# One sent row per token and expert, and a down projection in 512-column products, in a transformer layer with experts

**Profiler page.** How to read it: one execution, slowest core, us unless ns; L and a number is a source line. 1 busy time by engine, 2 the same in 40 slices (tenths; PEclk the granted TensorE clock), 3 DMA queues, 4 the chain that set the end, 5 groups by cost and what they waited for, 6 DMA issues and landing times.

```text
span 654.1 us, 10833 instructions
## 1 busy us (share of the span) xinstructions
PE 519.2 (79%) x3406; PEld 287.6 (44%) x3406; DVE 324.8 (50%) x939; ACT 364.7 (56%) x563; POOL 223.0 (34%) x423
## 2 busy tenths in 40 slices
PE   1678899979999899999894791686857789999840
PEld 1563233333333333333332250375846677777730
DVE  6884657635713274234666444467293333333315
ACT  3355788937998799978583472151421244444410
POOL 5401101011010211024122115632647378777740
PEclk9786998979999999999698786798879699999965
DMA  8999900000000000014100202210111223232229
GB/s 225 278 277 268 242 3 1 2 1 1 1 1 1 2 1 1 1 33 111 56 23 23 77 23 90 77 30 23 62 38 58 76 89 97 87 97 83 82 87 338
DMA packets 48969, 50.12 MB, mean 77 GB/s; under 512 B 7128, under 2 KB 46648, under 8 KB 48920
## 3 DMA queue, kind: packets, MB, share of 16 engines
q1 hardware_dynamic: 45512, 40.08, 22.7%
q0 software_dynamic: 3408, 9.39, 3.8%
HBM read 19.94 MB, written 29.53 MB: 76 GB/s over the span
## 4 chain that ended last, share of the span: by engine, by line
PE 56%; DVE 17%; issue 9%; POOL 7%; ACT 5%; DMA 3%; SPq 1%; ACTq 0%; DVEq 0%; POOLq 0%
PE ps L1446 18%; PE ps L1426 12%; PE ps L1626 5%; PE ps L1410 5%; ACT prob L687 4%; PE ps L1652 3%; PE ps L1566 2%; POOL rows_by_expert L556 2%; PE ps L1455 2%; POOL pair_out L632 2%; PE ps L1638 2%; DVE qk L957 1%; PE ps L1376 1%; DMA yfin<-pair_out 1%; PE ps L1474 1%
## 5 line engine op out<-in xcount | busy, mean ns | idle before, releaser
L687 ACT ACTIVATE prob<-ps 128x1024 f32<-128x1024 f32 (+3 forms) x320 | 262.6, 919 | 103.1 <-PE ps L1426 101.9
L1446 PE MATMUL ps<-prob,v_sb 128*32 128x512 f32 (+3 forms) x1280 | 161.3, 579 | 26.9 <-POOL prob L530 17.3
L1426 PE MATMUL ps<-qk 50*128 50x512 f32 (+3 forms) x640 | 122.1, 448 | 7.9 <-ACT prob L687 4.8
L530 POOL TENSOR_SCALAR_AFFINE_SELECT prob<-prob 128x512 f32<-128x512 f32 x64 | 41.1, 644 | 247.2 <-ACT prob L687 247.1
L1426 PEld LDWEIGHTS ps<-qk 50*128 50x128 f32 x640 | 54.6, 197 | 90.4 <-ACT prob L687 66.4
L957 DVE CAST qk<-ps 128x512 fp32r<-128x512 f32 (+1 forms) x48 | 33.1, 690 | 68.8 <-PE ps L1410 68.7
L1446 PEld LDWEIGHTS ps<-prob,v_sb 128*32 128x32 f32 x1280 | 25.9, 111 | 74.4 <-issue 28.9
L1307 DVE SCALAR_TENSOR_TENSOR hid<-sil,meta_w,ps 128x176 f32<-128x176 f32 x39 | 15.5, 397 | 71.2 <-issue 64.8
L632 POOL DMA_INDIRECT pair_out<-yo,meta_i x39 | 41.8, 1071 | 18.4 <-POOL meta_i L622 10.0
L537 POOL TENSOR_TENSOR w_lo<-stage,w_hi 128x704 fp32r<-128x704 f32 (+1 forms) x16 | 23.9, 1494 | 63.2 <-DVE w_hi L1053 63.2
L1410 PE MATMUL ps<-ident,stack 128*128 128x128 f32 x192 | 33.5, 300 | 10.5 <-DVE qk L957 8.5
(11 more groups left out here) (215 smaller groups left out, 905.8 us busy)
## 6 DMA issues: line engine op xcount, KB each, us to landing
rows_by_expert<-pads SPq DMA_DIRECT2D x9, 1957.5 KB, 24.5
xg<-rows_by_expert SPq DMA_DIRECT2D x39, 130.5 KB, 2.1
yfin<-pair_out SPq DMA_DIRECT2D x8, 512.0 KB, 7.4
stage<-in_w SPq DMA_DIRECT2D x8, 352.0 KB
x_sb<-in_x SPq DMA_DIRECT2D x4, 512.0 KB, 6.7
res<-in_x SPq DMA_DIRECT2D x4, 512.0 KB, 3.6
out<-y_sb SPq DMA_DIRECT2D x4, 512.0 KB, 5.2
stage<-in_w SPq DMA_DIRECT2D x8, 176.0 KB
```

The source lines that it names most:

```text
L530: nc.gpsimd.affine_select(out=t, in_=t, compare_op=ALU.is_ge, fill=0.0, base=0, pattern=[[0, HPG], [1, P]], channel_multiplier=-1).then_in ...
L687: nc.scalar.activation(prob[:, u % NPB, 2 * hf:2 * hf + 2, c0:CH], ps[:, b:b + 2, c0:CH], ACT.Exp, scale=SCALE).then_inc(exp_done, 1)
L1426: ins = M(ps[:, 2 * (n % NSB) + h, c0:CH], qk[rows, par, PAIRS, kt * P:(kt + 1) * P], qk[rows, par, hf, j * CH + c0:(j + 1) * CH], start=T ...
L1446: ins = M(ps[VW * h:VW * (h + 1), O_BANK, c0:CH], v_sb[:, kt, :], prob[:, u % NPB, h, c0:CH], start=(kt == 0), stop=(u == LAST_OF[j]), ski ...
```

**Old kernel.**

| | before |
|---|---|
| median of 3 runs | 658.2 us |
| the profiled execution, its own time | 656.02 us |
| its span in the profile | 654.1 us |
| TensorE matmul busy | 519.2 us (79%) |
| VectorE busy | 324.8 us (50%) |
| ScalarE busy | 364.7 us (56%) |
| GpSimd busy | 223.0 us (34%) |
| chain that ended last | PE 56%, DVE 17%, issue 9%, POOL 7%, ACT 5%, DMA 3% |

**Reference program.**

```python
x = x + attention(layernorm(x))          # (1, 2048, 256)
xf = layernorm(x)
scores = sigmoid(xf @ w_router)          # (2048, 8)
top_vals, top_idx = top_k(scores, 2)
top_vals = top_vals / sum(top_vals)
for e in range(8):
    he = silu(xf @ w1[e]) * (xf @ w3[e])         # 176 wide
    out = out + combine[:, e:e + 1] * (he @ w2[e])
shared = silu(xf @ ws1) * (xf @ ws3) @ ws2       # 352 wide
return x + out + shared
```

**Modification.** The row shrinks from 261 to 258 values: 256 values, an integer place in `pair_out`, one weight. The chunk buffer holds the rows twice, once for each expert; GpSimd (chunks 0 and 1) or ScalarE (2 and 3) copies the values. `unpack` goes away; weight and place are read straight from the loaded tile. The empty places of the lists get their own numbers in a second pass over DRAM. `w2_hi` and `w2_lo` stand beside each other, so that one product of 512 columns does both; the two halves are added afterwards by ScalarE (copy) and VectorE (sum). The steps after attention use two PSUM banks in turn instead of one. The order of steps, weight pieces and sends is written anew: 9 weight pieces come before the end of attention, not 11; 3 of them are waited for before the shared expert; 4 low parts are done by VectorE. Some waits that others cover are dropped.

```diff
-EXPERT, WEIGHT, TOKEN = D, D + 2, D + 4
-ROW = D + 5
+ID, WEIGHT = D, D + 1
+ROW = D + 2
...
-EARLY_PIECES = len(PIECES)
+SHARED_PIECES, EARLY_PIECES, POOL_PIECES = KD + 1, 9, 15
...
+        def bank_of(use):
+
+            after_attention = use - X_LAST - len(ORDER) + uses(AFTER)
+            return O_BANK if after_attention > 1 and after_attention % 2 == 0 else X_BANK
...
+            def second_copy(j):
+
+                pool.wait_ge(x2_ready, j + 1)
+                nc.gpsimd.tensor_copy(xs_of[j][:, 1, :, 0:D], xs_of[j][:, 0, :, 0:D]).then_inc(copied_pool, 1)
...
             for u in range(NU):
                 if on_diagonal(u):
                     mask(NKV - 1, u)
                 for n in LOW_PIECES.get(u, ()):
+                    if n == 5:
+                        send_rows(0, 0)
+                        send_rows(0, 1)
+                        second_copy(1)
+                    if n == 4:
+                        second_copy(0)
                     low_piece(n)
...
-                if u == 23:
-                    send_rows(0, 0)
-                    send_rows(0, 1)
...
-            def unpack(i):
...
-                link(nc.gpsimd.tensor_scalar(one, xg[:, b, EXPERT:WEIGHT], te[:, 0, i:i + 1], 1.0, ALU.is_equal, ALU.mult))
-                nc.gpsimd.tensor_scalar(to, xg[:, b, TOKEN:ROW], dumps[:, i % NYO:i % NYO + 1], 0.0, ALU.min, ALU.add)
-                link(nc.gpsimd.tensor_tensor(scaled, one, xg[:, b, WEIGHT:TOKEN], ALU.mult))
...
+            for i in range(TILES):
+                pool.wait_ge(yo_ready, i + 1)
+                nc.gpsimd.indirect_dma_start(
+                    out=pair_d, out_offset=bass.IndirectOffsetOnAxis(ap=xg[:, i % NXG, ID:ID + 1].bitcast(I32), axis=0),
+                    in_=yo[:, i % NYO, :], in_offset=None).then_inc(landed[i % NYO], 16)
...
-                nc.scalar.copy(yo[:, i % NYO, :], ps[:, 4 + i % 2, 0:D]).then_inc(yo_ready, 1)
+                nc.scalar.copy(yl[:, i % 2, :], ps[:, 4 + i % 2, D:2 * D]).then_inc(yl_ready, 1)
...
+            def tile_out(i):
+                if i >= NYO:
+                    dve.wait_ge(landed[i % NYO], 16 * (i // NYO))
+                dve.wait_ge(yl_ready, i + 1)
+                V.tensor_tensor(yo[:, i % NYO, :], ps[:, 4 + i % 2, 0:D], yl[:, i % 2, :], ALU.add).then_inc(yo_ready, 1)
...
             choose(1)
-            high_piece(9)
-            high_piece(10)
+            place(1)
             row_stats(2, LN)
-            place(1)
             scale_x2(2)
+            high_piece(8)
...
-                n = 0
-                for a, w in ((ht_hi, w2_hi), (ht_hi, w2_lo), (ht_lo, w2_hi)):
-                    for h in range(2):
-                        ins = M(ps[:, 4 + i % 2, 0:D], a[0:FH, i % 2, h, :],
-                                w[0:FH, h, bass.ds(e, 1), :].rearrange("p e d -> p (e d)"), start=(n == 0),
-                                stop=(n == 5))
-                        n += 1
+                for h in range(2):
+                    M(ps[:, 4 + i % 2, :], ht_hi[0:FH, i % 2, h, :],
+                      w2_parts[0:FH, h, bass.ds(e, 1), :, :].rearrange("p e c d -> p (e c d)"), start=(h == 0),
+                      stop=False, skip_group_check=True)
+                for h in range(2):
+                    ins = M(ps[:, 4 + i % 2, 0:D], ht_lo[0:FH, i % 2, h, :],
+                            w2_parts[0:FH, h, bass.ds(e, 1), 0, :].rearrange("p e d -> p (e d)"), start=False,
+                            stop=(h == 1), skip_group_check=True)
...
             for i in range(TILES + 2):
                 if i < TILES:
-                    expert[i] = nc.tensor.value_load(tile_e[0:1, i:i + 1], min_val=0, max_val=E - 1)
                     tile_up(i, expert[i])
                 if 1 <= i <= TILES:
                     tile_turn_hidden(i - 1)
                 if i + 2 < TILES:
                     tile_turn(i + 2)
+                    expert.append(expert_of(i + 2))
                 if i >= 2:
                     tile_down(i - 2, expert[i - 2])
```

More of the change, by code:

```diff
@@ L108 @@
 ORDER = [v for u in sorted(LAST_GROUP) for v in LAST_GROUP[u]] + [v for u in sorted(AFTER) for v in AFTER[u]]
-DOWN_PIECE_AT = {n: n - 1 for n in range(1, 1 + len(PIECES) - EARLY_PIECES)}
-EXP_AT = {23: 0, 33: 1}
-EXP_AFTER = {2: 2, 6: 3}
+LATE_PIECE_AT = {1: 9, 2: 10, 3: 11, 4: 12, 5: 13, 6: 14, 8: 15, 9: 16, 11: 17, 12: 18}
+EXP_AT = {19: 0, 31: 1}
+EXP_AFTER = {1: 2, 6: 3}
 LOW_PIECES = {3: range(0, 3), 11: range(3, 5), 23: range(5, EARLY_PIECES)}
@@ L192, in build @@
         hid_lo = sb("hid_lo", [P, 2, CH], F32R)
+        tail = ExitStack()
+        xs_3 = sb("xs_3", [P, 2, TPC, ROW], F32, tail)
+        tail.close()
         xt_hi = sb("xt_hi", [P, 2, KD, P], F32R)
@@ L198, in build @@
         last = ExitStack()
+        sb("hold_xs_3", [P, 2 * TPC * ROW - 8 * P * KD], F32, last)
         yT_hi = sb("yT_hi", [P, KD, CH], F32R, last)
@@ L201, in build @@
         res = sb("res", [P, TPC, D], F32, last)
-        xs = sb("xs", [P, 2, TPC, ROW], F32, last)
+        xs_0 = sb("xs_0", [P, 2, TPC, ROW], F32, last)
         cmp_ = sb("cmp_", [P, 2, TPC, E, E], F32, last)
+        xs_1 = sb("xs_1", [P, 2, TPC, ROW], F32, last)
         last.close()
@@ L241, in build @@
         pads = sb("pads", [P, 1, ROW], F32, prep)
+        pad_ids = sb("pad_ids", [P, ROWS // P, 1], I32, prep)
         prep.close()
+        over_x2 = ExitStack()
+        yfin = sb("yfin", [P, NC, 2, TPC, D], F32, over_x2)
+        over_x2.close()
+        x2T = sb("x2T", [P, NC, 2, KD, CH], F32R)
         w13_hi = sb("w13_hi", [P, KD, E, UP], F32R)
@@ L251, in build @@
         stage = sb("stage", [P, NST, PIECE_COLS], F32)
[L252 to L256, removed]
+        x2T_hi, x2T_lo = ([x2T[:, NC - 1 - j, h] for j in range(NC)] for h in range(2))
         ps = ctx.enter_context(nc.psum_tensor("ps", [P, 8, CH], F32))
@@ L304, in build @@
         ids_ready = sem("ids_ready")
+        zeroed = sem("zeroed")
+        copied_pool = sem("copied_pool")
+        copied_act = sem("copied_act")
         padded = sem("padded")
-        sent = sem("sent")
+        sent = [sem(f"sent{j}") for j in range(NC)]
         h1_ready = sem("h1_ready")
@@ L396, in _ @@
                 sp.dma_start(rows_d[b * PADS * P:(b + 1) * PADS * P, :].rearrange("(k p) c -> p k c", p=P),
-                             pads[:].broadcast_to([P, PADS, ROW])).then_inc(padded, 16)
+                             pads[:].broadcast_to([P, PADS, ROW])).then_inc(zeroed, 16)
+            sp.wait_ge(zeroed, 16 * (ROWS // (PADS * P)))
+            for b in range(ROWS // (PADS * P)):
+                sp.dma_start(rows_d[b * PADS * P:(b + 1) * PADS * P, ID:ID + 1].rearrange("(k p) c -> p k c", p=P),
+                             pad_ids[:, b * PADS:(b + 1) * PADS, :].bitcast(F32),
+                             allow_slow_non_contiguous=True).then_inc(padded, 16)
             sp.wait_ge(s_ready, 2 * NU * (NKV - 1))
@@ L430, in _ @@
             sp.wait_ge(rows_ready, 1)
-            sp.wait_ge(sent, 16 * 2 * NT)
+            for j in range(NC):
+                sp.wait_ge(sent[j], 16 * 2 * TPC)
             for i in range(TILES):
@@ L545, in number_rows @@
             def number_rows(j):
-                if j >= 2:
-                    pool.wait_ge(sent, 16 * 2 * TPC * (j - 1))
-                else:
+                if j == 2:
+                    pool.wait_ge(sent[0], 16 * 2 * TPC)
+                if j == 0:
                     pool.wait_ge(x_full, step_use(0, 0))
[L551 to L558, removed]
+                nc.gpsimd.iota(xs_of[j][:, :, :, ID].bitcast(I32), pattern=[[T, 2], [P, TPC]], base=j * CH,
+                               channel_multiplier=1).then_inc(ids_ready, 1)
+            def second_copy(j):
+                pool.wait_ge(x2_ready, j + 1)
+                nc.gpsimd.tensor_copy(xs_of[j][:, 1, :, 0:D], xs_of[j][:, 0, :, 0:D]).then_inc(copied_pool, 1)
             def send_rows(j, part):
@@ L564, in send_rows @@
                     pool.wait_ge(ids_ready, j + 1)
+                    if j < 2:
+                        pool.wait_ge(copied_pool, j + 1)
+                    else:
+                        pool.wait_ge(copied_act, j - 1)
                     pool.wait_ge(slots_ready, j + 1)
@@ new lines, in _ @@
+            hidden_low(0)
+            late_pieces(9, 10)
+            hidden_low(1)
+            late_pieces(10, 11)
+            hidden_low(2)
+            late_pieces(11, 12)
+            hidden_low(3)
+            send_rows(2, 0)
+            hidden_low(4)
+            send_rows(2, 1)
+            hidden_low(5)
+            late_pieces(12, 13)
+            hidden_low(6)
+            late_pieces(13, 14)
+            hidden_low(7)
+            late_pieces(14, POOL_PIECES)
+            send_rows(3, 0)
@@ L637, in _ @@
+            hidden_low(8)
+            send_rows(3, 1)
+            hidden_low(9)
+            hidden_low(10)
+            hidden_low(11)
+            for i in range(TILES):
```

(96 more changed lines are left out.)

239 lines of the change are left out of this document (100 added, 139 removed).

**Forecast.** It took GpSimd's scatters and unpacking to bound the tiles at 2.90 us, then TensorE at about 2.65. Its sum was 658.2 - 9 - 11 - 5 = 633 us; it predicted 634, range 620 to 650.

**Effect.** Run time went down by 10.2%.

The changed kernel takes 589.85 us (median of 4 runs, 588.77 to 594.61); the kernel before took 658.84 us beside it. The ratio is 0.8977, with a 95% interval of 0.891 to 0.9044. That is 67 us less at the middle of the ratio (658.84 x 0.1023), where the prediction gave 24.

The account below looks back on a forecast made before the run.

Parts of the forecast that it names:

- All three of its terms: Savings of 9 us in the last attention group, 11 us in the tiles, 5 us between them.
- The tiles: 39 tiles: without unpacking, the pace falls from GpSimd's 2.90 us to TensorE's about 2.65; about 11 us saved.
- TensorE's own floor: In the tiles: TensorE, busy 105.34 of 118 us or 2.70 a tile, would set about 2.65 us a tile.
- The down projection: In the tiles: four down products instead of six, the same 1,536 columns, counted as almost nothing.
- The last attention group: Last group: a shorter TensorE wait before the mask and an earlier output copy, together about 9 us saved.
- one stand of TensorE: Last attention group: TensorE's 17.33 us wait behind a mask shrinks to about 12 us, as sends precede late weight pieces.
- the output copy behind the mask: Last attention group: VectorE work no longer follows the mask, so the later output copy gains about 4 us more.
- Between attention and tiles: 88 us holding 63.85 us of TensorE work: shorter waits less costs of added copies and VectorE pieces; net about 5 us.
- the two banks and the three pieces waited for: Between attention and tiles: alternating two banks and needing only three weight pieces at the start shorten waits; no separate size.
- The rival of a slower kernel: Second copies and moved pieces delay last sends and first tile some 15 us, tiles 2.85 us; about 668 us; slower 0.05.

**Why the prediction was right in direction and wrong in size.**

The prediction said faster and gave 634 us with a range of 620 to 650. The time is 589.85 us. All three of its terms had the right sign, and all three were too small.

**The tiles, forecast 11 us, measured 31.0 us: the main cause.** The prediction said that GpSimd set 2.90 us a tile, a scatter and five unpacking instructions back to back, and that without the unpacking TensorE would set the pace. Both are shown. With the unpacking left out of the kernel before, a tile took 2.12 us and the kernel 27 us less (629.78 against 656.86 us); that kernel takes a weight that is not the chosen one and writes its results to places in sequence, but the changed kernel writes them to the real places and takes 2.10 us a tile. With five such instructions put back into the changed kernel, four tiles ahead of the scatter, a tile took 2.77 us and the kernel 23 us more than the changed one (613.29 against 589.85 us).

The step that failed is TensorE's own floor. The prediction took TensorE's busy time, 105.34 us in the stage or 2.70 a tile, for what TensorE needs, and so set 2.65 us a tile. The same products, with nothing to wait for, need 2.12 us, and those of the changed kernel 2.10. The busy time of an engine that starts and stops also counts what the next product would have covered: at the same clock of 1.00 the kernel before was busy 2.63 us a tile, and the same products without the unpacking 2.11. The floor could have been read from the distances between starts. One tile of TensorE's products in the kernel before, in order of time (`w_hi` with `xt` is the up product, `ident` a turn, `w` with `ht` the down product):

```profile
573.51 0.58 PE L1626 MATMUL ps<-w_hi,xt_hi 128*128 x2 [0.29 <-issue]
...
573.93 0.48 PE L1626 MATMUL ps<-w_lo,xt_hi 128*128 x2
...
574.25 0.48 PE L1626 MATMUL ps<-w_hi,xt_lo 128*128 x2
...
574.66 0.42 PE L1638 MATMUL ps<-ident,hid 128*88 128x128 f32 x2
...
574.91 0.38 PE L1614 MATMUL ps<-ident,xg 128*128 128x128 f32 x2
...
575.14 0.51 PE L1652 MATMUL ps<-w_hi,ht_hi 88*128 x2
...
575.48 0.40 PE L1652 MATMUL ps<-w_lo,ht_hi 88*128 x2
...
575.72 0.40 PE L1652 MATMUL ps<-w_hi,ht_lo 88*128 x2
```

Pairs of up products follow each other in 0.32 us where nothing holds them up (573.93 to 574.25), pairs of 256-column down products in 0.24 (575.48 to 575.72), and behind the two pairs of turns the next pair starts after 0.25 and 0.23. Three up, three down and both turns make 0.96 + 0.72 + 0.48 = 2.16 us, an estimate that would have put the gain at 39 x 0.74, about 29 us. A smaller slip does not matter beside this: from 2.90 to 2.65 us are 0.25, not 0.28, so the forecast's own figures give 10 us and not 11.

The Trainium skill, "TensorE: Matmul & The Clock Gate", section "Step-by-step: what each phase is for", says that the drain of one matmul overlaps the filling of the next, so that a stream goes by its columns and a single product costs more; the trace agrees, with pairs recorded at 0.48 us that follow each other every 0.32. The Trainium skill, "Perfetto Trace Analysis", section "Identifying the Most-Contended Engine", warns that matmul busy time is no good measure of how near TensorE is to its limit, and gives as the reason that pipelined instructions look smaller in the trace. The trace agrees with the warning, but here the busy time was larger than the need (2.63 us against 2.11), because the engine was being held up.

**The down projection, forecast as almost nothing: right.** With six products of 256 columns put back, 1,536 columns as before, a tile took 2.11 us instead of 2.10 and the kernel 593.24 us, with 3.3 us of the difference ahead of the tiles in the trace. The moved register load is worth nothing either: with the load put back ahead of the up product a tile took 2.10 us and the kernel 591.11 us. The trace before showed 0.24 to 0.29 us of idle time at that place, but it went away with the unpacking while the load stayed.

**The last attention group, forecast 9 us, measured 15.1 us** (15.8 up to the last mask, and 0.7 lost from there to the end of attention). The prediction read one stand of TensorE of 17.33 us before that mask and said that about 12 us of it would stay; 8.5 us stayed, a gain of 8.8 where 5 was forecast. It added about 4 us for the output copy behind the mask, and this step failed. The copy does run sooner, 0.6 us behind the end of attention's last product and not 3.1, but TensorE had gone on with twelve products of the shared expert in the meantime, and its waits for the copy and for the scaling behind it were 0.78 and 1.00 us, 1.8 in all.

The other 7 us lie ahead of the mask, where the prediction had read nothing. TensorE had waited 6.57 us for an output copy that stood behind the choice of experts in VectorE's list, and 3.41 us for a chunk's scaled rows; these waits are now 0.73 and 1.55 us, while 3.8 us of new ones came up. The prediction's reason, that the sends come before the late weight pieces, is not enough. Moving the sends alone in the kernel before gave 656.21 against 656.83 us: the stand before the mask shrank to 6.98 us, and a new wait of 9.84 us came up earlier, because the weight pieces behind the sends freed their staging buffer late. With the place step of the first chunk worked out ahead of the output copy as well, the mask came 4.8 us earlier and the kernel took 648.99 us, 8 less. The rest was not isolated. Two weight pieces fewer in this stretch, and the second chunk's placing and scaling done before the mask, are what the trace suggests.

What the clock adds was not isolated. In the kernel before, TensorE did nothing from 400 to 412 us at a granted clock of 0.50 (1.2 GHz), and the next 6 us were granted 0.66. The changed kernel pays the same way behind its shorter stand: 0.63 from the mask to the end of attention, against 0.60 before. Over the whole execution the mean rose from 0.891 to 0.920; with the unpacking left out of the kernel before it was 0.883, in a kernel 27 us faster.

**Between attention and tiles, forecast 5 us, measured 17.6 us.** Here the term of the sum was too small, and most of the gain stays unexplained. The prediction named the two banks and the three pieces waited for. With one bank again the stage, from the first product of the shared expert to the first tile, took 82.9 us instead of 77.0, so the second bank carries about 5.9 of the 17.6 us. TensorE's waits in this stage that the profile lists were 25.9 us in the kernel before, 11.9 in the changed one and 16.4 in the one with a single bank. The largest before, 7.1 us ahead of a place step, is gone. What the fewer pieces at the start and the new order of VectorE's steps are worth by themselves was not tried, so the cause of the other 11.7 us is open.

The rival of a slower kernel (late sends, tiles at 2.85 us) did not come up: the last send ends about 6 us before the first tile's first product, against 4.9 before, and the tiles run at 2.10 us. Its 668 us do not follow from its own terms either, since 658.2 + 15 - 39 x 0.05 is 671.

**What to carry to other kernels.**

When one engine's wait goes away, ask for the next engine's floor from the distance between starts of back-to-back instructions, at the same clock, and not from its busy time while it was being held up. A long wait for an engine with a fixed order is often only the last of a ring (send, weight piece, staging buffer, VectorE's next step, product): moving one member moves the wait, so look at what each moved instruction now holds up. Small bookkeeping instructions between an engine's large ones cost their full list time once the engine is the pace-setter; attach the data to the row instead, and check who produces what the engine waits for, since a sum moved to another engine can close a loop. Divide two traces at the same instruction when stages are compared, since work that overlaps the end of a stage is otherwise counted in one trace on this side and in the other on that side.

**What the runs showed that was not expected.**

- Five GpSimd instructions one or two elements wide cost 0.19 to 0.32 us each and, with their gaps, 1.65 us between two scatters (542.18 to 543.83), more than the scatter itself (1.07).
- The same five instructions, in a list order that closed a loop with VectorE, made a tile of the changed kernel 4.68 us and the kernel 685.44 us, more than the kernel before; unpacked two tiles further ahead they made it 2.77.
- The scatter itself was recorded with 1.08 us at the median in the kernels that unpack, and with 0.96 to 0.97 us in those that do not. Over 39 tiles that is 0.11 x 39, about 4 us of GpSimd's time that the five instructions' own rows do not show. Why it is so was not tried.
